# Expert blocks weighted on evacuation and added into a table in DRAM by accumulating transfers, with the shared expert of all batches ahead of them

**Trace summary.** One profiled execution on the slowest core, in us unless ns is written; L12 is line 12 of the kernel. 1 busy time (PEld: TensorE's weight loads), 2 busy tenths in 40 slices (PEclk: granted clock), 3 DMA queues, 4 the chain that ended last, 5 costly groups with the idle time before them and its releaser, 6 DMA issues.

```text
span 585.7 us, 9502 instructions
## 1 busy us (share of the span) xinstructions
PE 518.4 (89%) x2297; PEld 269.6 (46%) x2298; DVE 392.8 (67%) x881; ACT 229.1 (39%) x477; POOL 112.8 (19%) x125
## 2 busy tenths in 40 slices
PE   4589489999999999999998786899999999999942
PEld 2344212222332242233534644577777777775522
DVE  5887899899889989996448536354544444443544
ACT  2333105677666756666442231233332323332110
POOL 1133560011000000011000775000000000000774
PEclk9988857999999999999889599899999999999977
DMA  7569720243222222300019964121121111210454
GB/s 246 152 209 252 209 84 2 76 107 73 65 64 65 63 64 81 89 21 2 1 29 376 364 249 150 39 61 63 63 63 63 63 63 59 66 50 31 144 155 132
DMA packets 48059, 61.60 MB, mean 105 GB/s; under 512 B 7737, under 2 KB 42402, under 8 KB 48034
## 3 DMA queue, kind: packets, MB, share of 16 engines
q1 hardware_dynamic: 44962, 52.90, 30.4%
q0 software_dynamic: 3072, 8.39, 4.5%
HBM read 41.48 MB, written 19.66 MB: 104 GB/s over the span
## 4 chain that ended last, share of the span: by engine, by line
PE 57%; DVE 16%; POOL 9%; issue 7%; DMA 5%; ACT 3%; SPq 1%; DVEq 0%; POOLq 0%; ACTq 0%
PE ps L1508 16%; PE ps L1341 9%; PE ps L1525 8%; PE ps L1394 8%; DVE nmax L874 5%; PE ps L1317 5%; POOL slot_rows L587 5%; POOL work L598 4%; PE ps L1517 2%; ACT arena L658 2%; PE ps L1330 2%; DMA xres<-in_x 2%; PE ps L1499 2%; PE ps L1274 2%; DMA work<-block_results,place 1%
## 5 line engine op out<-in xcount | busy, mean ns | idle before, releaser
L658 ACT ACTIVATE arena<-ps 128x512 f32<-128x512 f32 x256 | 135.5, 600 | 101.3 <-PE ps L1394 100.2
L874 DVE TENSOR_REDUCE nmax<-ps 128x1 f32<-128x512 f32 x256 | 161.3, 673 | 14.4 <-PE ps L1317 14.0
L1317 PE MATMUL ps<-arena 112*128 112x512 bf16 x256 | 102.9, 409 | 8.4 <-DVE nmax L874 7.4
L1508 PE MATMUL ps<-arena,work 128*128 x312 | 107.0, 467 | 0.5 <-ACT work L722 0.5
L1394 PE MATMUL ps<-arena 114*128 114x512 bf16 x256 | 97.1, 390 | 3.7 <-ACT arena L658 2.5
L1341 PE MATMUL ps<-arena 128*32 128x512 f32 x512 | 69.0, 611 | 1.0 <-DVE tA L896 1.0
L598 POOL DMA_INDIRECT work<-block_results,place x32 | 30.5, 953 | 187.7 <-DMA block_results<-work 178.2
L1508 PEld LDWEIGHTS ps<-arena,work 128*128 128x128 f32 x312 | 55.5, 192 | 22.5 <-issue 4.5
L1394 PEld LDWEIGHTS ps<-arena 114*128 114x128 bf16 x256 | 25.0, 99 | 81.5 <-ACT arena L658 49.2
L1525 PE MATMUL ps<-arena,work 128*128 (+1 forms) x234 | 57.1, 379 | 0.7 <-ACT work L735 0.7
L1196 DVE TENSOR_TENSOR work<-ps,arena 128x352 f32<-128x352 f32 x39 | 20.5, 525 | 46.7 <-PE ps L1508 46.7
(11 more groups left out here) (153 smaller groups left out, 535.7 us busy)
## 6 DMA issues: line engine op xcount, KB each, us to landing
arena<-q_parts SPq DMA_DIRECT2D x32, 192.0 KB, 3.6
arena<-k_parts SPq DMA_DIRECT2D x32, 192.0 KB, 3.9
arena<-in_L_ffn_w SPq DMA_DIRECT2D x16, 352.0 KB
work<-slot_rows SPq DMA_DIRECT2D x39, 128.0 KB, 2.0
block_results<-work SPq DMA_DIRECT2D x39, 128.0 KB, 1.7
arena<-in_L_ffn_b SPq DMA_DIRECT2D x2, 1408.0 KB
xres<-in_x SPq DMA_DIRECT2D x4, 512.0 KB, 8.0
work<-in_ctx SPq DMA_DIRECT2D x4, 512.0 KB, 7.2
```

Source lines behind the costliest of these rows:

```text
L658: act.activation(probs[:, GH * (t % 2) + j, :], ps[:, BS2 + S2_BANK[n], :], ACT.Exp).then_inc(s_exp, 1)
L874: dve.tensor_reduce(nmax[:, par, u:u + 1], ps[:, BR + bank, :], AX_X, ALU.max, negate=True).then_inc(s_rc, 1)
L1317: pe.matmul(ps[:, BR + bank, :], q_st[0:SR, slot_, j, P * c:P * c + P], k_st[0:SR, slot_, j, :], start=True, stop=True).then_inc(s_rp, 1)
L1508: ins = pe.matmul(ps[:, 1 + 2 * par + half, 0:F], xbT[:, par, k, :], w13_sb[:, ex, k, F * half:F * half + F], start=(k == 0), stop=(k == K ...
```

**Old kernel.**

| what | before |
|---|---|
| median time of three runs | 586.81 us |
| the profiled execution's own time | 587.67 us |
| its span | 585.7 us |
| granted TensorE clock over the span | 0.931 of full speed |
| TensorE busy (matmul) | 518.4 us, 89% |
| VectorE busy | 392.8 us, 67% |
| ScalarE busy | 229.1 us, 39% |
| GpSimd busy | 112.8 us, 19% |

**Computes.**

```python
x = x + attention(layernorm(x), ctx, ctx)         # 16 heads of 16; weights Wq, bq for q, k and v; Wo, bo after
t = layernorm(x).reshape(2048, 256)               # T = 2048 tokens, D = 256
scores = softmax(t @ gate_w.T)                    # 8 experts
_, idx = top_k(scores + gate_b, 2)                # two experts for each token
w = take_along_axis(scores, idx)                  # their weights
expert_e = lambda t: silu((t @ w1[e] + b1[e]) * (t @ w3[e] + b3[e])) @ w2[e] + b2[e]    # 256 -> 352 -> 256
y = w[:, 0] * expert_idx0(t) + w[:, 1] * expert_idx1(t)
z = silu((t @ sw1 + sb1) * (t @ sw3 + sb3)) @ sw2 + sb2                                # shared expert
x = x + (y + z).reshape(4, 512, 256)
```

**Patch.**

- The row of a token that is scattered to its slots grows from 256 to 260 floats: behind the normalised token come the difference of its two weights, the weight of its second choice, its first choice (less 8), and its number, as an integer. Weights are therefore worked out right after each choice of experts.
- In a block, VectorE reads these four values (`side`), compares the first choice with the block's expert, and from that forms the weight of each slot and its token's number. The evacuation multiplies by the weight.
- Instead of a store, GpSimd issues one indirect transfer for each block that adds its 128 rows to the rows of their tokens in a table in DRAM. Each of these waits for the one before it to be complete. Slots that are not taken add nothing that matters: they go to 128 spare rows of the table.
- SyncE fills the table at first with the residual and the shared expert's result, one transfer for each batch, once that batch's shared expert is done. The first addition waits for all four.
- The shared expert of batches 2 and 3 moves ahead of the blocks.
- The places, the gathers and the combining additions go away; at the end one transfer copies the table from DRAM to the output.

```diff
-    EARLY = 1
+    XW = D + 4
...
-    out_v = out.rearrange("b (j p) d -> (b j) p d", p=P)
+    out_v = out.rearrange("b s d -> (b s) d").rearrange("(p r) d -> p (r d)", p=P)
...
-    xs_dram = nc.dram_tensor("slot_rows", (SPARE + SPARE_BLOCKS * P, D), F32).ap()
-    os_dram = nc.dram_tensor("block_results", (MAX_BLOCKS * P, D), F32).ap()
+    xs_dram = nc.dram_tensor("slot_rows", (SPARE + SPARE_BLOCKS * P, XW), F32).ap()
+    acc_dram = nc.dram_tensor("sums", (T + P, D), F32).ap()
...
-        xn = sb("xn", [P, NT, D])
+        xn = sb("xn", [P, NT, XW])
...
+            sp.dma_start(acc_dram[T:T + P, :], zrow[:, 0:D]).then_inc(s_init, 16)
...
-                sp.wait_ge(s_xbp, n + 1)
+                sp.wait_ge(s_side, n + 1)
...
-            def results_out(n, par):
-                sp.wait_ge(s_oe, n + 3)
-                sp.dma_start(os_dram.rearrange("(n p) d -> n p d", p=P)[n], e_o[:, par, :]).then_inc(s_os[par], 16)
+            def sums_start(b):
+                sp.wait_ge(s_y1, 1 + 2 * b + 2)
+                sp.dma_start(acc_dram[S * b:S * b + S, :].rearrange("(j p) d -> p j d", p=P),
+                             xres[:, TB * b:TB * b + TB, :]).then_inc(s_init, 16)
...
             sp.wait_ge(s_blk, 1)
-            first = [first_slot(n) for n in range(2)]
+            first_of = [first_slot(n) for n in range(2)]
+            sums_start(0)
             sp.wait_ge(s_zero, 16 + 16 * E)
             sp.wait_ge(s_scat, 16 * TOP_K * NT)
-            for n in range(AHEAD):
-                rows_in(n, n % 2, first[n] if n < 2 else first_slot(n))
+            for n in range(2):
+                rows_in(n, n, first_of[n])
+            for b in range(1, B):
+                sums_start(b)
+            for n in range(2, AHEAD):
+                rows_in(n, n % 2, first_slot(n))
 
             def blocks(n, par, r):
                 rows_in(n + AHEAD, par, first_slot(n + AHEAD))
-                results_out(n, par)
 
             NP = (MAX_BLOCKS - AHEAD) // 2 * 2
             pairs(sp, NP, blocks)
-            for n in range(NP, MAX_BLOCKS):
-                if n + AHEAD < MAX_BLOCKS:
-                    rows_in(n + AHEAD, n % 2, first_slot(n + AHEAD))
-                results_out(n, n % 2)
-
-            for j in range(NT):
-                sp.wait_ge(s_fin, j + 1)
-                sp.dma_start(out_v[j], xres[:, j, :]).then_inc(s_out, 16)
-            sp.wait_ge(s_out, 16 * NT)
+            for n in range(NP + AHEAD, MAX_BLOCKS):
+                rows_in(n, n % 2, first_slot(n))
+
+            sp.wait_ge(s_add[0], 16 * ((MAX_BLOCKS + 1) // 2))
+            sp.wait_ge(s_add[1], 16 * (MAX_BLOCKS // 2))
+            sp.dma_start(out_v, acc_dram[0:T, :].rearrange("(p r) d -> p (r d)", p=P)).then_inc(s_out, 16)
+            sp.wait_ge(s_out, 16)
...
+            pool.iota(xn_i[:, :, D + 3], [[P, NT]], base=0, channel_multiplier=1).then_inc(s_const, 1)
+            pool.wait_ge(s_const, 11)
+            pool.iota(zrow[:, :].bitcast(I32)[:, D + 3:XW], [[1, 1]], base=T, channel_multiplier=1).then_inc(s_const, 1)
...
-            pool.wait_ge(s_place, 1)
-
-            pool.wait_ge(s_os[0], 16 * ((MAX_BLOCKS + 1) // 2) + 16)
-            pool.wait_ge(s_os[1], 16 * (MAX_BLOCKS // 2) + 16)
-            for j in range(NT):
-                if j >= 4:
-                    pool.wait_ge(s_fin, j - 3)
-                for k in range(TOP_K):
-                    pool.indirect_dma_start(
-                        out=gath[:, j % 4, k, :], out_offset=None, in_=os_dram,
-                        in_offset=bass.IndirectOffsetOnAxis(ap=place[:, k, j:j + 1], axis=0)).then_inc(s_g[j % 4], 16)
+
+            pool.wait_ge(s_init, 16 * (B + 1))
+            for n in range(MAX_BLOCKS):
+                pool.wait_ge(s_oe, n + 3)
+                if n:
+                    pool.wait_ge(s_add[1 - n % 2], 16 * ((n + 1) // 2))
+                pool.indirect_dma_start(
+                    out=acc_dram, out_offset=bass.IndirectOffsetOnAxis(ap=token[:, n % 4:n % 4 + 1], axis=0),
+                    in_=e_o[:, n % 2, :], in_offset=None, compute_op=ALU.add).then_inc(s_add[n % 2], 16)
...
-            for b in range(1, SB):
+            for b in range(1, B):
                 shared(b)
-            for c in range(EARLY):
-                sh_first(SB, c)
-            for c in range(EARLY):
-                sh_silu(SB, c)
 
...
-            for c in range(EARLY, FC):
-                sh_first(SB, c)
-                sh_silu(SB, c)
-            for b in range(SB + 1, B):
-                shared(b)
...
-                    link(dve.tensor_reduce(rt2[:, js], cand[:, js, :], AX_X, ALU.min))
-                    link(dve.tensor_tensor(oneh[:, k, js, :], over_j(iota_e[:, :], n), over_e(rt2[:, js], n), ALU.is_equal))
+                    at = rt2[:, js] if k else xn[:, js, D + 2]
+                    link(dve.tensor_reduce(at, cand[:, js, :], AX_X, ALU.min))
+                    link(dve.tensor_tensor(oneh[:, k, js, :], over_j(iota_e[:, :], n),
+                                           at.rearrange("p (j a) -> p j a", a=1).to_broadcast([P, n, E]), ALU.is_equal))
...
             def weights(lo, hi):
 
                 js = slice(lo, hi)
-                for k in range(TOP_K):
-                    link(dve.tensor_tensor(cand[:, js, :], sco[:, js, :], oneh[:, k, js, :], ALU.mult))
-                    link(dve.reduce_sum(rw[:, k, js], cand[:, js, :], axis=AX_X))
-
-            def places():
-
...
+                link(dve.tensor_tensor(cand[:, js, :], sco[:, js, :], oneh[:, 0, js, :], ALU.mult))
+                link(dve.reduce_sum(rt1[:, js], cand[:, js, :], axis=AX_X))
+                link(dve.tensor_tensor(cand[:, js, :], sco[:, js, :], oneh[:, 1, js, :], ALU.mult))
+                link(dve.reduce_sum(xn[:, js, D + 1], cand[:, js, :], axis=AX_X))
+                link(dve.tensor_tensor(xn[:, js, D], rt1[:, js], xn[:, js, D + 1], ALU.subtract))
...
+                dve.tensor_scalar_add(blkm[:, :], blkf[:, :], -float(E)).then_inc(s_blkm, 1)
...
             choose(0, 0, NT - TB)
+            weights(0, NT - TB)
             sh_product(0, 0)
...
             choose(1, NT - TB, NT)
+            weights(NT - TB, NT)
...
             sh_add(1, 0)
             sh_add(1, 1)
-            for ch in range(EARLY):
-                sh_product(SB, ch)
-            weights(0, NT)
-            places()
+            for b in range(2, B):
+                for ch in range(FC):
+                    sh_product(b, ch)
+                for half in range(2):
+                    sh_add(b, half)
             dve.wait_ge(s_up1, FC * SB)
             link(dve.memset(e_hT[96:128, :, FC - 1, :], 1.0))
-            dve.wait_ge(s_h1, FC * SB + EARLY)
+            dve.wait_ge(s_h1, FC * B)
...
-            def results(n, par, r):
+            def side(n, q):
+                dve.wait_ge(s_xbp, n + 3)
+                row = xb[:, q % 2, :]
+                dve.tensor_tensor(first[:, q:q + 1], row[:, D + 2:D + 3], blkm[:, bass.ds(n, 1)], ALU.is_equal).then_inc(s_first, 1)
+                dve.tensor_copy(token[:, q:q + 1], row[:, D + 3:XW].bitcast(I32))
+                dve.wait_ge(s_first, n + 1)
+                dve.scalar_tensor_tensor(wslot[:, q:q + 1], row[:, D:D + 1], first[:, q:q + 1], row[:, D + 1:D + 2],
+                                         ALU.mult, ALU.add).then_inc(s_side, 1)
+
+            def results(n, q, r):
+                par = q % 2
                 dve.wait_ge(s_o, n + 3)
-                dve.wait_ge(s_os[par], 16 * r + 16)
-                dve.tensor_copy(e_o[:, par, :], ps[:, 6 + par, 0:D]).then_inc(s_oe, 1)
-
+                dve.wait_ge(s_side, n + 3)
+                if not isinstance(n, int) or n >= 2:
+                    dve.wait_ge(s_add[par], 16 * r)
+                dve.tensor_scalar(e_o[:, par, :], ps[:, 6 + par, 0:D], wslot[:, q:q + 1], None, ALU.mult).then_inc(s_oe, 1)
+
+            dve.wait_ge(s_blkm, 1)
+            side(0, 0)
+            side(1, 1)
             blocks(0, 0)
 
-            def pair(n, par, r):
-                blocks(n + 1, 1 - par)
-                results(n, par, r)
-
-            NP = (MAX_BLOCKS - 1) // 2 * 2
-            pairs(dve, NP, pair)
+            def step(n, q, r):
+                blocks(n + 1, 1 - q % 2)
+                results(n, q, r)
+                side(n + 2, (q + 2) % 4)
+
+            for n in range(4):
+                step(n, n, n // 2)
+            NP = (MAX_BLOCKS - 2) // 4 * 4
+            quads(dve, 4, NP, step)
             for n in range(NP, MAX_BLOCKS):
                 if n + 1 < MAX_BLOCKS:
                     blocks(n + 1, 1 - n % 2)
-                results(n, n % 2, n // 2)
-
-
-            A4 = A3 + MAX_BLOCKS
-
-            def combine(j):
-                dve.wait_ge(s_g[j % 4], 32 * (j // 4) + 32)
-                dve.scalar_tensor_tensor(xres[:, j, :], gath[:, j % 4, 0, :], rw[:, 0, j:j + 1], xres[:, j, :],
-                                         ALU.mult, ALU.add).then_inc(s_dve, 1)
```

(87 more changed lines are left out.)

**Predicted.** The prediction took TensorE's matmuls to bound the blocks and GpSimd's gathers the tail. It summed 586.8 - 34 (tail) + 28.5 (shared expert ahead) + 1 (weights) + about 1.5 (later rows) = 584 us, range 573 to 611.

**After the run.** The kernel now needs 0.93% more time.

| | before | after |
|---|---|---|
| median time, five runs each | 586.81 us (584.84 to 591.0) | 592.75 us (588.84 to 594.06) |
| ratio to before, 95% interval | | 1.0093 (1.0053 to 1.0133) |
| the profiled execution's time / span | 587.67 / 585.7 us | 588.84 / 587.1 us |

What follows compares the result with a forecast made beforehand.

Steps and rivals of the forecast that it cites:

- the chain of additions: In the blocks, each addition waits for the one before; at 3.5 us plus GpSimd's wake it barely fits 4.22 us.
- outlying case: In the blocks, one addition with its wait takes 5.0 us and paces 39 blocks: 30 us more, 614 us.
- The tail: After the last block's evacuation, 48.5 us bound by GpSimd's gathers shrinks to about 14 us: 34 us saved.
- the table's final copy: At the end, copying 2.1 MB from the table to the output, both in DRAM: estimated 10 us.
- The shared expert ahead of the blocks: On TensorE, 29 us of products move ahead and 4.5 us of waits are added; blocks start about 28.5 us later.
- the weights: Ahead of the blocks, computing the weights earlier on VectorE may add 1 us.
- Later rows behind the table's first fill: Rows arriving later because of the table's first fill: about 1.5 us added.
- VectorE's three small operations in each block: In the blocks, three tiny operations each on VectorE, which was busy for only half of the stage; no time added.

**Why the prediction was wrong: the additions pace the blocks.**

The forecast was 584 us, 3 us less than before; measured were 592.75 us against 586.81, 6 us more. That lies inside the stated range of 573 to 611 us, but the small gain that the sum promised did not come, and what took it away was the term put at nothing, the chain of additions. Main cause: each block's accumulating transfer waits for the one before it, and one such transfer takes 3.8 us to land and GpSimd another 0.7 us to start the next, 4.50 us, while TensorE needs 4.22 us for a block. The 39 transfers took 171.2 us from first to last. When odd and even blocks added into separate tables, so that each transfer waited only for the one two blocks back, and nothing else changed, the kernel took 583.67 us, 9.1 us less than the changed kernel (about 8 by the ratio of each to the kernel before) and a little less than before (587.01 us beside it). With the same one-at-a-time order, but a plain write in place of the addition, it took 579.37 us. Both leave out part of the result: the first never adds its second table back, the second keeps no sums. They show the cause, and are not versions to use.

- **The step that failed: "at 3.5 us and the wake of the engine that fits into 4.22 us, barely".** This was the forecast's word on the chain of additions, which its sum put at nothing. The first term was too small and the second had no number. A landing of 3.5 us was assumed for the addition, from 2.7 us for a plain gather; 3.8 us was measured, and 2.6 us for the plain write of the same rows. The wake of GpSimd, from a landing to its next transfer, is 0.7 us. The trace of before held it: the last store was issued at 537.68 us, had landed 1.69 us later, and the first gather began at 540.19 us, 0.82 us after that. 3.5 + 0.82 is 4.32, over 4.22 already, and costs 39 x 0.10 = 3.9 us; the measured 4.50 costs 39 x 0.28 = 10.9. The forecast should have written the two terms down and made a paced chain its likeliest case. It had one only as an outlying case, at 5.0 us for each and 30 us in all.
- **The tail.** 34 us were to be saved, 31.0 were. From the issue of the table's final copy to the end of the span it was 9.0 us, where 10 had been estimated. The rest is the same chain again: after the last evacuation two transfers were still to run, one after the other, where the forecast had one; with two tables the tail was 13.8 us, 3.7 less and nearly the 14 of the forecast.
- **The shared expert ahead of the blocks.** 29.5 us were forecast, with the weights, and 30.4 measured. Right, and so is the reason: moved alone it made the kernel 27.2 us slower (614.25 us against 587.01), because the 48.5 us tail of gathers stayed at 48.3 us without it. It had cost nothing where it was.
- **Later rows behind the table's first fill, +1.5 us.** No such wait shows. TensorE went from the shared expert's last product straight to the first block's transposition, at 392.33 us.
- **VectorE's three small operations in each block.** Harmless, as forecast: with all of them and a plain write it is 159.6 us from the first block's evacuation to the last one's, exactly as before the change; with the chained additions it is 167.4.

The change therefore trades a tail of 48.5 us for a tail of 12 to 14 us (17.5 with the chain of additions) and 30 us of work that had been hidden. Without the paced chain 3 to 8 us of gain are left (583.67 and 579.37 us in the two kernels without it, 587.01 before; what it would cost to keep all the sums is in neither), and the chain of additions takes more than all of it.

**What to carry to other kernels.**

When every transfer of a chain must wait for the one before, write its period down as landing plus the time from a landing to the issuing engine's next instruction, take both from rows, and compare it with the period of the stage that it follows. A difference of 7% (4.50 against 4.22 us) is paid once for every block. Here it came to 11.6 us (171.2 us from the first addition to the last, 159.6 from the first evacuation to the last where nothing holds the blocks up): 7.8 us stretched the blocks, and the rest was a backlog worked off behind the last one. A second, independent destination halves the demand without making anything faster; what it costs to fill it and to add it back was not measured. And before work is moved out of a tail, ask what the tail waits for: work that hides behind a slower engine costs nothing there and its full length anywhere else.

**What the runs showed of the hardware.**

- An addition into DRAM by an indirect transfer of 128 rows of 1 KB lands a median of 3.8 us after the start of GpSimd's instruction, a plain write of the same rows 2.6 us; the instruction takes 1.56 against 0.96 us, and each addition brings 96 more packets.
- The Trainium skill, page "DMA: Bandwidth & Descriptors", section "Rules for kernel authors", says that an accumulating transfer reads its destination and writes it later and that nothing holds the bytes in between, so that the earlier transfer's semaphore has to be waited for. No run here drops that wait on a shared table; the two tables keep it for each.
- From a landing to the start of GpSimd's next indirect transfer it is 0.7 to 0.8 us (0.74 before the last addition of the changed kernel, 0.82 before the first gather of the kernel before the change), also where nothing else remains to be waited for.
- Left open: with two tables the blocks still took 3.7 us longer than with plain writes. TensorE's step comes out in turn at about 4.2 and 4.5 us there, and the waits of the weight load of line 1507 that no other engine ended add up to 6.5 us between 410 and 560 us, against 2.4 us for the same loads with plain writes:

```profile
PEld ps L1507 <- issue: 6.5, 17, 0.4
```

```profile
PEld ps L1506 <- issue: 2.4, 14, 0.2
```

The first row is of two tables, the second of plain writes (us in total, times, longest). What holds TensorE's sequencer there these traces don't show, and no run was made for it.
